# A gated cross-attention kernel: who splits the latents of groups 1 to 3 into high and low parts

## What was changed

For group 0 nothing changes. For groups 1 to 3 ScalarE evicts the latents once, to `kvT`; GpSimd copies that from SBUF to `latT_hi` with rounding, waits for that copy, and subtracts to get `latT_lo`. In GpSimd's order the pair stands behind `scale_rows(0)` for group 1, behind `norm_half(3, 0)` for group 2 and behind `norm_half(6, 1)` for group 3. TensorE's order is the same.

```diff
--- before.py
+++ after.py
@@ -753,8 +753,9 @@
                 if g == 0:
                     act.wait_ge(cols_in, 16)
                 act.wait_ge(kvT_done, g + 1)
-                act.activation(latT_hi[:, e, :, :], kvT_rows(g)[:, :, F:KV], ACT.Identity, scale=col[:, GL:GL + 1],
-                               bias=col[:, BL:BL + 1]).then_inc(latT_hi_done, 1)
+                if g == 0:
+                    act.activation(latT_hi[:, e, :, :], kvT_rows(g)[:, :, F:KV], ACT.Identity, scale=col[:, GL:GL + 1],
+                                   bias=col[:, BL:BL + 1]).then_inc(latT_hi_done, 1)
                 act.activation(kvT[:, e, :, F:KV], kvT_rows(g)[:, :, F:KV], ACT.Identity, scale=col[:, GL:GL + 1],
                                bias=col[:, BL:BL + 1]).then_inc(kvT_out, 1)
 
@@ -1214,7 +1215,6 @@
             b_lo_part(1)
             mask_half(0, 1)
             max_half(0, 1)
-            lat_lo(1)
             mask_half(1, 0)
             max_half(1, 0)
             rsum_half(0, 1)
@@ -1246,7 +1246,6 @@
             rsum_half(3, 0)
             u_lo_half(0, 1)
             u_lo_half(1, 0)
-            lat_lo(2)
             max_half(3, 1)
             pt_lo_half(2, 0)
             pt_lo_half(2, 1)
@@ -1288,7 +1287,6 @@
             max_half(7, 1)
             pt_lo_half(5, 0)
             pt_lo_half(5, 1)
-            lat_lo(3)
             rsum_half(7, 0)
             rsum_half(7, 1)
             mask_half(8, 0)
@@ -1468,6 +1466,15 @@
                 pool.wait_ge(ln_var, g + 1)
                 pool.tensor_tensor(kv_r[:, g % 2, :], kv_w[:, g % 2, :], minus_half[:, :], ALU.pow).then_inc(ln_rstd, 1)
 
+            def lat_hi(g):
+                pool.wait_ge(kvT_out, 2 * g + 1)
+                pool.tensor_copy(latT_hi[:, g % 2, :, :], kvT[:, g % 2, :, F:KV]).then_inc(latT_hi_done, 1)
+
+            def lat_lo(g):
+                pool.wait_ge(latT_hi_done, g + 1)
+                pool.tensor_tensor(latT_lo[:, g % 2, :, :], kvT[:, g % 2, :, F:KV], latT_hi[:, g % 2, :, :].bitcast(F32),
+                                   ALU.subtract).then_inc(latT_lo_done, 1)
+
             def mask_rows():
                 pool.wait_ge(mask_in, 16)
                 pool.tensor_scalar(mask_add[:, :, :].rearrange("p b f -> p (b f)"),
@@ -1516,6 +1523,8 @@
             rstd(1)
             norm_half(0, 0)
             scale_rows(0)
+            lat_hi(1)
+            lat_lo(1)
             norm_half(0, 1)
             shift_rows(0)
             scale_rows(1)
@@ -1528,6 +1537,8 @@
             norm_half(2, 0)
             norm_half(2, 1)
             norm_half(3, 0)
+            lat_hi(2)
+            lat_lo(2)
             norm_half(3, 1)
             norm_half(4, 0)
             norm_half(4, 1)
@@ -1543,6 +1554,8 @@
             rows_hi(2)
             norm_half(6, 0)
             norm_half(6, 1)
+            lat_hi(3)
+            lat_lo(3)
             norm_half(7, 0)
             b_sum_part(0)
             shift_rows(3)
```

## What the kernel has to compute

```python
def _L0_xattn_ref(features, masks, latents, gm, bm, gl, bl, Wq, Wk, Wv, Wo):
    x = _layernorm(features, gm, bm)
    lat = _layernorm(latents, gl, bl)
    q = (lat @ Wq).reshape(b, q_len, HEADS, DIM_HEAD).transpose(0, 2, 1, 3)
    kv_input = jnp.concatenate([x, lat], axis=1)
    ...
    k = (kv_input @ Wk).reshape(b, f + q_len, HEADS, DIM_HEAD).transpose(0, 2, 1, 3)
    v = (kv_input @ Wv).reshape(b, f + q_len, HEADS, DIM_HEAD).transpose(0, 2, 1, 3)
    sim = jnp.einsum('bhqd,bhfd->bhqf', q * SCALE, k)
    ...
    alphas = jax.nn.softmax(sim, axis=-1)
    out = jnp.einsum('bhqf,bhfd->bhqd', alphas, v)
    return out.transpose(0, 2, 1, 3).reshape(b, q_len, INNER) @ Wo
...
x = x + jnp.tanh(g_xattn[0]) * _L0_xattn_ref(ctx_1024, mask, _layernorm(x), gm, bm, gl, bl, Wq, Wk, Wv, Wo)
x = x + jnp.tanh(g_ffn[0]) * _L0_ffn_ref(_layernorm(x), ...)
```

## The kernel as it stood

| what | before |
|---|---|
| time, median of 3 runs | 147.13 us (146.87 to 147.41) |
| profiled execution | 146.89 us, its span 145.1 us |
| TensorE busy (matmul) | 138.2 us, 95% |
| ScalarE busy | 114.5 us, 79% |
| VectorE busy | 106.4 us, 73% |
| GpSimd busy | 68.3 us, 47% |
| ScalarE eviction to `latT_hi`, L756 | 4, 583 ns each (median) |
| VectorE `latT_lo`, L1055 | 4, 421 ns each (median) |
| between 35 and 52 us: TensorE, ScalarE, VectorE, GpSimd busy | 17.00, 16.94, 14.82, 10.03 us of 17 |
| group 3: `kvT` latents start, `latT_lo` starts, first `t_beside` matmul | 63.10, 63.88, 64.54 us |

### Profiler output for the unedited kernel

One profiled execution on the slowest core, in us unless ns is written; L12 is line 12 of the kernel. 1 busy time (PEld: TensorE's weight loads), 2 busy tenths in 40 slices (PEclk: granted clock), 3 DMA queues, 4 the chain that ended last, 5 costly groups with the idle time before them and its releaser, 6 DMA issues.

```text
span 145.1 us, 3137 instructions; the slowest of 8 cores (144.0 to 145.1 us)
## 1 busy us (share of the span) xinstructions
PE 138.2 (95%) x1069; PEld 123.3 (85%) x1069; DVE 106.4 (73%) x279; ACT 114.5 (79%) x400; POOL 68.3 (47%) x76
## 2 busy tenths in 40 slices
PE   6998999999999999999999999999999999999960
PEld 2377989989989999999999999999999999996630
DVE  1547799999898859678887587697979564656651
ACT  1256498999999999999999968968984893697820
POOL 1204144995802998849307995526333370143000
PEclk9999999999999999999999999999999999999997
DMA  3949900004000000000000000000000000000112
GB/s 84 249 138 315 273 10 5 5 0 145 0 0 0 5 0 2 0 5 0 0 5 0 2 2 2 5 0 0 0 5 0 0 0 5 2 0 0 36 37 76
DMA packets 3296, 5.11 MB, mean 35 GB/s; under 512 B 624, under 2 KB 1776, under 8 KB 3280
## 3 DMA queue, kind: packets, MB, share of 16 engines
q1 hardware_dynamic: 2768, 4.24, 10.0%
q10 hardware_dynamic: 512, 0.66, 1.5%
HBM read 4.38 MB, written 0.52 MB: 34 GB/s over the span
## 4 chain that ended last, share of the span: by engine, by line
PE 93%; DVE 2%; issue 1%; POOL 1%; ACT 0%; POOLq 0%; DVEq 0%
PE bank L376 20%; PE bank L317 15%; PE bank L319 14%; PE bank L318 14%; PE bank L421 10%; PE bank L459 5%; PE bank L557 5%; PE bank L324 2%; PE bank L529 2%; PE bank L339 1%; PE bank L515 1%; PE bank L502 1%; PE bank L410 1%; DVE a_lo L1060 1%; PE bank L477 1%
## 5 line engine op out<-in xcount | busy, mean ns | idle before, releaser
L789 ACT ACTIVATE probs<-bank,neg_max 128x128 f32<-128x128 f32 x128 | 46.2, 403 | 3.3 <-DVE neg_max L1085 3.3
L1428 POOL TENSOR_TENSOR probs<-probs,rsum 128x512 f32<-128x512 f32 x32 | 33.0, 1042 | 31.2 <-DVE rsum L1092 31.1
L376 PE MATMUL bank<-kvT,tT 128*128 128x128 f32 x256 | 33.7, 275 | 0.0
L376 PEld LDWEIGHTS bank<-kvT,tT 128*128 128x128 f32 x256 | 31.9, 191 | 2.1 <-ACT probs L789 0.7
L789 ACT ACTIVATION_READ_ACCUMULATOR probs<-bank,neg_max 128x1 f32 x128 | 31.0, 243 | 0.0
L1102 DVE TENSOR_TENSOR pt_lo<-bank,pt_hi 128x512 fp32r<-128x512 f32 x30 | 19.9, 683 | 4.0 <-ACT pt_hi L796 4.0
L1085 DVE TENSOR_REDUCE neg_max<-bank 128x4 f32<-128x512 f32 x32 | 21.9, 684 | 0.6
L770 ACT ACTIVATE tT<-bank 128x512 f32<-128x512 f32 x29 | 18.4, 634 | 3.9 <-PE bank L319 3.6
L796 ACT ACTIVATE pt_hi<-bank 128x512 fp32r<-128x512 f32 x30 | 17.7, 623 | 4.3 <-PE bank L421 3.0
L1080 DVE TENSOR_TENSOR bank<-bank,mask_add 128x256 f32<-128x256 f32 x32 | 13.7, 427 | 9.2 <-PE bank L376 8.9
L317 PE MATMUL bank<-latT_hi,a_hi 128*128 128x256 f32 x64 | 19.7, 308 | 0.4 <-DVE a_lo L1060 0.4
(11 more groups left out here) (104 smaller groups left out, 268.4 us busy)
## 6 DMA issues: line engine op xcount, KB each, us to landing
w_qk<-wkT SPq DMA_DIRECT2D x2, 256.0 KB, 4.4
w_qk<-wqT ACTq DMA_DIRECT2D x2, 256.0 KB, 5.6
w_vo<-wvT SPq DMA_DIRECT2D x1, 512.0 KB, 5.5
w_vo<-wo SPq DMA_DIRECT2D x1, 512.0 KB, 6.5
raw<-kv_in SPq DMA_DIRECT2D x1, 512.0 KB, 8.3
x<-x_in SPq DMA_DIRECT2D x1, 512.0 KB, 3.8
out<-raw SPq DMA_DIRECT2D x3, 128.0 KB, 1.8
raw<-kv_in SPq DMA_DIRECT2D x1, 256.0 KB, 3.9
```

The costliest lines, as they stand in the source:

```text
L376: mm = pe.matmul(sc_bank[h][:, n * P:(n + 1) * P], tT[:, g % 2, k, 2 * c:2 * c + 2, :].rearrange("p h q -> p (h q)"), kvT[:, g % 2, k, :], ...
L789: mm = act.activation(probs[:, e, c, :], sc_bank[h][:, n * P:(n + 1) * P], ACT.Exp, bias=neg_max[:, e, c:c + 1], accum_out=sums[:, e, c:c ...
L1428: pool.tensor_tensor(v, v, rsum[:, s % 2, HB * h:HB * (h + 1)].unsqueeze(2).to_broadcast([P, HB, KV]), ALU.mult).then_inc(probs_done, 1)
```

## Timing with the edit

New time over old: 1.0072, so slower.

The changed kernel took 147.99 us (median of 21 runs) against 146.91 us of the kernel before in the same runs: a ratio of 1.0072, 95% interval 1.0050 to 1.0095, so slower by 1.06 us (0.73 to 1.40 us). Where cores ran at a lower granted clock they are left out of the comparisons: the ratio is without one of the 21 runs of the change (164.37 us, two cores at 0.83), and since on the chip of four of the experiments cores 0 to 3 stood at about 0.98 in nearly every execution, of the kernel before too, the experiments are compared on cores 4 to 7, where their clock was above 0.99.

What follows compares the result with a forecast made beforehand. The prediction took TensorE to set the pace: +1.0 us of added waits in the three groups, less some 0.4 us of waits for ScalarE, gave +0.6 us, 147.7 us, with a range from 146.9 to 148.4 us.

Steps and rivals of the forecast that it cites:

- Group 1: First product of group 1: GpSimd is free only at 22.79 us, so TensorE begins some 0.45 us later.
- Group 2: Low latents of group 2: GpSimd's three normalisations end at 39.43 us, so TensorE begins another 0.45 us later.
- Group 3: Low latents of group 3: GpSimd free in time, eviction ends about 0.45 us earlier, longer pair costs about 0.1 us.
- The term that failed: TensorE's three waits for ScalarE's softmax rows: ScalarE runs ahead, giving back some 0.4 us of 0.7 us.
- the strongest counter: 35 to 70 us: ScalarE holds TensorE back; relieved by 1.7 us, kernel takes 146.5 us; faster by over 0.3%: chance 0.12.

## Review

### Why the prediction was right, but for one term

**The main cause.** The kernel lost 1.06 us (147.99 against 146.91 us, ratio 1.0072) because TensorE, which has no slack in this stretch, waited for the low part of the latents, which comes later from GpSimd than it came from VectorE. With GpSimd's added work left in place and only TensorE's wait for it taken away (TensorE multiplied the latents of group 0 in every group instead), cores 4 to 7 took 144.30 us against 144.35 us of the kernel before on the same chip; with the change they took 145.25 us, on other chips. From 11 to 85 us, read from one trace each, it is 73.5 us without the wait, 73.55 us before and 74.6 us with the change.

**Group 1, predicted +0.45 us, measured +0.49 us.** The step was: GpSimd is in a scaling of 1.3 us when the eviction ends, so the pair starts late. With the change for this group alone cores 4 to 7 took 0.5 us more, and with the pair put ahead of that scaling the loss of this group vanished (11 us to 28 us took 17.4 us as before, 17.8 us with the change).

**Group 2, predicted +0.45 us, measured +0.44 us.** The size was right; the prediction read it from where GpSimd's three normalisations end, plus 1.1 us for the pair. The place in line was the smaller part of the reason. With the pair ahead of the third normalisation the stretch that holds group 2 (28 to 62 us) was still 0.3 us longer than before, where the change has 0.5 us: cast and subtraction take 1.2 us in series (0.40 and 0.74 us with the handover), where VectorE took 0.42 us. Only when ScalarE's eviction was also moved ahead by one eviction did the loss go, to a ratio of 1.001 (0.9974 to 1.0046).

**Group 3, predicted +0.1 us, measured +0.10 us** in the trace. With the change for this group alone cores 4 to 7 took 0.15 us more, which is within their scatter, and the stretch that holds the group (62 to 85 us) 0.05 us more.

**The term that failed: some 0.4 us given back out of TensorE's 0.7 us of waits for ScalarE.** It was 0. The prediction had a direction for it (ScalarE runs ahead), but no row for its size. Those waits, of 0.31, 0.24 and 0.16 us, are 0.7 us in the changed kernel too, and 0.30, 0.24 and 0.16 us with TensorE's new waits taken away. With nobody splitting the latents at all (three evictions off ScalarE, 1.3 us off VectorE, nothing added) the kernel took 0.9996 of the time before (0.9966 to 1.0025), and of its stretches only the one from 28 to 62 us was shorter, by 0.1 us. ScalarE was busy, but the time freed ended in its next wait. After group 1's eviction it idles for VectorE's row maximum, 1.02 us instead of 0.56 us; later it waits longer for TensorE's products, 4.9 us in all instead of 3.6 us. With TensorE's new waits taken away and the relief kept, ScalarE still waited 0.4 us longer for VectorE's maxima (3.7 us) and 0.4 us longer for TensorE's products (4.0 us); where the rest of the freed time went (1.7 us by the records, about 1.35 us by their starts), no row names. The exponentials that TensorE waits for lie behind those waits of ScalarE. So the time came out at +1.06 us instead of +0.6 us, which is the sum of the three added waits, 1.03 us, without the refund. The forecast of 147.7 us came near the measured 147.99 us because this term was small, and not because it was right.

**Two smaller readings.** VectorE's low part of group 2 showed 0.26 us of idle weight loading before, and the prediction set the new start against it as if that wait were lost time. TensorE's matmuls were still running then: taking the wait away shortened the stretch by 0.1 us. And the strongest counter, ScalarE as the hidden pace of the stretch from 35 to 70 us, was tested by the run in which nobody splits the latents and by the change for group 3 alone (no stretch shorter than before): it is not.

**The price of the pair, and its neighbours.** The subtraction took GpSimd 729 ns (median) where it took VectorE 421 ns, 1.7 times. The Trainium skill, GPSIMD Engine Reference, Engine selection, has GpSimd about two times slower than VectorE for elementwise operations with two inputs; the trace is somewhat below that. VectorE's row maxima, which read PSUM, took 684 ns on average with 3.4 us more on GpSimd, and 684 ns before. The Trainium skill, SBUF — State Buffer, Who interferes with whom, says that a VectorE instruction with at most one input in SBUF does not contend with GpSimd outside the two-port modes; the trace agrees.

### What to carry to other kernels

Moving a small operation off a busy engine is worth what the next join lets through: look at what ended the idle time of that engine right behind the operation, and if it already waits there (0.56 us here), the freed time only lengthens that wait. Price the move by the moment at which the consumer gets the result, with the new engine's place in line and the whole serial chain counted; a half-idle engine (47% here) that is in the middle of something else, and takes 1.2 us where 0.42 us did it, adds directly to a bound engine. If the move is wanted for other reasons, start its producer earlier in every engine's order: here that brought the loss to nothing (ratio 1.001, 0.9974 to 1.0046).

### What the runs showed that was not expected

An idle weight load of TensorE is not yet lost time. In the kernel before it was idle for 0.26 us before group 2, and the stretch became only 0.1 us shorter without it; in the changed kernel it was idle for 0.62 and 0.73 us, the matmuls themselves for 0.43 and 0.29 us, and the lag grew by 0.49 and 0.44 us. In all three what counted lay between the two.

The entry of the kernel can move by as much as the whole effect: in the trace of the kernel with the pair earlier the late arrival of the weights `wo` held up TensorE's fold of B by 1.0 us and 0.6 us on two of cores 4 to 7. Stretches that begin after the data are in place tell differences of 0.1 us that spans don't.
